# A long kernel's setup in another order: filter first, context after, vectors by matmul

**Profile.** How to read it: one execution, slowest core, us unless ns; L and a number is a source line. 1 busy time by engine, 2 the same in 40 slices (tenths; PEclk the granted TensorE clock), 3 DMA queues, 4 the chain that set the end, 5 groups by cost and what they waited for, 6 DMA issues and landing times. The chain is left out here.

```text
span 2504.6 us, 30818 instructions
## 1 busy us (share of the span) xinstructions
PE 2392.0 (96%) x10706; PEld 1956.5 (78%) x10706; DVE 1482.5 (59%) x2671; ACT 952.1 (38%) x1540; POOL 541.2 (22%) x588
## 2 busy tenths in 40 slices
PE   6889999999999997999999999999899999999997
PEld 4468888888888885787887887888678888888886
DVE  7568999989999897466666666665441221222121
ACT  4444444444444442333333333333442222222222
POOL 3211211212112120133433433433110000000000
PEclk9989999999999998999999999999899999999999
DMA  5721121111111113222222222222220110110111
GB/s 181 244 69 42 55 69 41 41 41 52 63 49 41 41 46 131 100 101 84 84 101 84 84 101 84 84 101 84 105 61 8 34 33 0 33 33 16 17 17 17
DMA packets 87745, 167.55 MB, mean 67 GB/s; under 512 B 13796, under 2 KB 14284, under 8 KB 87302
## 3 DMA queue, kind: packets, MB, share of 16 engines
q1 hardware_dynamic: 77958, 141.55, 16.4%
q0 software_dynamic: 9728, 25.24, 4.4%
HBM read 97.18 MB, written 66.28 MB: 65 GB/s over the span
## 5 line engine op out<-in xcount | busy, mean ns | idle before, releaser
L776 DVE TENSOR_TENSOR cf_hidl<-cf_up,cf_hidh 128x512 fp32r<-128x512 f32 x128 | 88.5, 692 | 536.9 <-ACT cf_hidh L765 536.9
L741 PE MATMUL bf_acc<-weights,bf_hidh 128*128 128x512 f32 x1024 | 340.5, 394 | 1.2 <-DVE weights L195 1.2
L741 PE MATMUL af_acc<-weights,af_hidh 128*128 128x512 f32 x1024 | 338.8, 392 | 0.0
L218 PE MATMUL bf_up<-bf_xTh,spectra 128*128 128x512 f32 x1024 | 317.4, 391 | 1.5 <-issue 1.5
L218 PE MATMUL af_up<-af_xTh,weights 128*128 128x512 f32 x1024 | 317.7, 392 | 0.0
L1032 DVE TENSOR_TENSOR a_ta<-a_ta,a_tb 128x512 f32<-128x512 f32 x288 | 229.1, 795 | 2.2
L218 PEld LDWEIGHTS bf_up<-bf_xTh,spectra 128*128 128x128 f32 x1024 | 193.5, 189 | 42.0 <-issue 1.8
L218 PEld LDWEIGHTS af_up<-af_xTh,weights 128*128 128x128 f32 x1024 | 193.5, 189 | 41.8
L741 PEld LDWEIGHTS bf_acc<-weights,bf_hidh 128*128 128x128 f32 x1024 | 192.4, 188 | 40.1 <-DVE weights L195 1.4
L741 PEld LDWEIGHTS af_acc<-weights,af_hidh 128*128 128x128 f32 x1024 | 192.4, 188 | 38.9
L776 DVE TENSOR_TENSOR bf_hidl<-bf_up,bf_hidh 128x512 fp32r<-128x512 f32 x128 | 87.8, 686 | 198.2 <-ACT bf_hidh L765 198.2
(11 more groups left out here) (166 smaller groups left out, 4077.7 us busy)
## 6 DMA issues: line engine op xcount, KB each, us to landing
y_mid<-tokens SPq DMA_DIRECT2D x32, 512.0 KB, 4.6
tokens<-y_mid SPq DMA_DIRECT2D x16, 1024.0 KB, 7.8
b_x<-in_x SPq DMA_DIRECT2D x16, 1024.0 KB, 5.5
out<-rk_u SPq DMA_DIRECT2D x16, 1024.0 KB, 4.3
tokens<-in_x SPq DMA_DIRECT2D x30, 512.0 KB, 7.1
tokens<-rows_by_rank SPq DMA_DIRECT2D x16, 512.0 KB, 4.3
weights_raw<-in_W SPq DMA_DIRECT2D x4, 1024.0 KB, 13.9
weights_raw<-in_W SPq DMA_DIRECT2D x8, 512.0 KB, 9.1
```

Of the source, the lines that this page charges most:

```text
L218: last = pe.matmul(out, a, b, start=(n == 0), stop=(n == len(pairs) - 1))
L741: last = pe.matmul(self.acc[t][:, :], a, b, start=(f == 0 and n == 0), stop=(f == self.nf - 1 and n == 2), skip_group_check=True)
L776: self.nc.vector.tensor_tensor(self.hid[1][:, f % 2, :], self.up[f % 2][:, :], self.hid[0][:, f % 2, :].bitcast(F32), ALU.subtract)\
```

**Starting point.**

| | before |
|---|---|
| median of three runs | 2506.38 us (2506.35 to 2507.56) |
| profiled execution, its own time | 2506.4 us |
| span in the profile | 2504.6 us |
| TensorE matmul busy | 2392.0 us (96%) |
| VectorE busy | 1482.5 us (59%) |
| ScalarE busy | 952.1 us (38%) |
| GpSimd busy | 541.2 us (22%) |
| mean granted clock | 0.983 |

**Computes.**

```python
z = z @ W_in + b_in                      # context, 16 x 77 rows
zn = _layernorm(z, g_ln, beta_ln)
h = jax.nn.silu(pe @ Wp1 + bp1) @ Wp2 + bp2      # filter, 1024 rows
window = jnp.exp(-jnp.arange(L) * jnp.exp(a[0]))
wfh = rfft(window[:, None] * h); fz = rfft(zn)
dcwhz = irfft(wfh * fz)[every second row]
xr = _ffn(x, g1, be1, W1a, b1a, W1b, b1b)   # layernorm(x)*g+be, silu(@W1+b1)@W2+b2, +x
y = _ffn(xr * dcwhz, g2, be2, W2a, b2a, W2b, b2b)
x = x + y
# second layer: scores, top half of the rows, gelu FFN of 2048, weighted add
```

**Patch.** Filter rows are computed ahead of the context tiles, and six of the twelve pieces are split beside the context. The filter's bias `bp2` and the context's bias `b_in` are added by one more matmul per tile (a constant of 1/32 over 64 partitions against the bias's high and low halves). ScalarE reads filter rows from PSUM and windows them; VectorE does both scale and shift of context rows; GpSimd keeps only the powers. The bias rows become columns by sixteen matmuls of one column, without DRAM. The wait for the swapped spectra moves from the start of `stage_a`'s VectorE program to the first multiplication that reads each part.

```diff
@@ TensorE, setup
-            for n in range(NH):
+            for n in range(NH - 2):
                 hidden(n)
-            ... ten context tiles, eight filter rows, be1 @ W1a, twelve spectra with be2 @ W2a between
+            for m in range(LT):
+                row(m)
+                if m < 2:
+                    hidden(NH - 2 + m)
+            for n in range(ZT):
+                z(n)
+            pe.wait_ge(s_wh, LT)
+            for n in range(RG):
+                spectrum(n)
+            for k in range(KC):
+                pe.wait_ge(s_w2a[k], 16)
+                bias_chunk(pe, bps, w2a[k], b_cols[1], k).then_inc(s_b, 1)
+            for n in range(RG, 2 * NP):
+                spectrum(n)
+            for k in range(KC):
+                m_w1.loaded(pe, k)
+                bias_chunk(pe, zps, m_w1.raw[:, k], be1c, k).then_inc(s_b, 1)
+            bias_to_column(0, bps[0])
+            bias_to_column(1, zps[0])
+            def row(m):          # z(n) in the same way
+                pe.matmul(out, mean[:, :], brow_split[:, 0, :], start=True, stop=False)
+                product(pe, out, [...], begun=True).then_inc(s_row, 1)
+            def bias_to_column(c, out):
+                pe.wait_ge(s_brow, 2 * c + 2)
+                for f in range(NF):
+                    at = slice(f % 4 * P, (f % 4 + 1) * P)
+                    last = pe.matmul(out[:, f:f + 1], wh[0:1, 2 * c + f // 4, at], ident[0:1, 0:1], start=True, ...)
@@ ScalarE, setup
+            def windowed(m):
+                nc.scalar.activation(wh[:, m % RB, :], row_ps[m % RP][:, :], ACT.Copy, scale=win_l[:, m:m + 1])
             for n in range(ZT):
                 z_hi(n)
+                if 3 <= n < 3 + RG // 2:
+                    piece_hi(2 * n - 6)
+                    piece_hi(2 * n - 5)
+            for n in range(RG):
+                g1_copy(n)
+                piece_hi(RG + n)
+                if n >= 2:
+                    m_w2.split_hi(act, n + 2)
             for k in range(KC):
                 m_w1.split_hi(act, k)
+                g1_copy(RG + k)
+            for f in range(4):
+                m_w2.split_hi(act, f)
+                if f < 2:
+                    g1_copy(RG + KC + f)
@@ VectorE, setup
-                nc.vector.tensor_tensor(z0[0:r, k, :], zps[k][0:r, :], vec["b_in"][0:r, :], ALU.add).then_inc(s_z0, 1)
-                nc.vector.bn_stats(stats[0:r, k, :], z0[0:r, k, :]).then_inc(s_zstat, 1)
+                nc.vector.bn_stats(stats[0:r, k, :], zps[k][0:r, :]).then_inc(s_zstat, 1)
+                nc.vector.scalar_tensor_tensor(z1[0:r, n % RZ, :], zps[k][0:r, :], mv[0:r, k, 0:1], vec["g_ln"][0:r, :],
+                                               ALU.subtract, ALU.mult).then_inc(s_zc, 1)
+                nc.vector.scalar_tensor_tensor(at, at, rstd[0:r, k:k + 1], vec["beta_ln"][0:r, :],
+                                               ALU.mult, ALU.add).then_inc(s_n, 1)
-                nc.vector.tensor_tensor(wh[:, m % RB, :], ps[m % R][:, :], bp2[:, :], ALU.add)
+            for n in range(ZT):
+                z_stats(n)
+                z_centre(n)
+                if n >= 1:
+                    z_lo(n - 1)
+                z_affine(n)
+                if 4 <= n < 4 + RG // 2:
+                    piece_lo(2 * n - 8)
+                    piece_lo(2 * n - 7)
@@ SyncE, setup: after the windowed rows are stored
+            for n in range(RG):
+                load_piece(n)
+            ... dft table, W2a, m_w2 parts 2 and 3
+            for n in range(ZT - 3):
+                store_z(n)
+            sp.wait_ge(s_mm, ZT)
+            m_w1.load(sp)
+            store_z(ZT - 3)
+            m_w2.load(sp, (0, 1))
+            store_z(ZT - 2)
+            for n in range(RG, 2 * NP):
+                load_piece(n)
+                if n == RG + 2:
+                    store_z(ZT - 1)
+            for q in range(NP // 2):
+                swap(sp, q)
@@ GpSimd, setup
-                nc.gpsimd.tensor_tensor(at, at, vec["g_ln"][0:r, :], ALU.mult).then_inc(s_gb, 1)
-                nc.gpsimd.tensor_tensor(at, at, vec["beta_ln"][0:r, :], ALU.add).then_inc(s_gb, 1)
@@ stage_a, VectorE
-            dve.wait_ge(s_g2, 96)
+                    if first and n == 0 and p % 2 == 0:
+                        dve.wait_ge(s_g2[p // 2], 32)
@@ stage_a, SyncE
-            sp.wait_ge(s_bst[1], 32)
-            sp.dma_start(b_bias[:, :], bias_dram[1].rearrange("(f p) -> p f", p=P), ...)
```

More of the change, by code:

```diff
@@ L61 @@
 RW = D + 2
+HALF = 32
+RP = 6
 class LayerNorm:
@@ L211, in passes, with product @@
     return ((a_hi, b_hi), (a_lo, b_hi), (a_hi, b_lo))
-def product(pe, out, terms):
+def product(pe, out, terms, begun=False):
     pairs = [p for t in terms for p in passes(*t)]
     for n, (a, b) in enumerate(pairs):
-        last = pe.matmul(out, a, b, start=(n == 0), stop=(n == len(pairs) - 1))
+        last = pe.matmul(out, a, b, start=(n == 0 and not begun), stop=(n == len(pairs) - 1))
     return last
@@ L310, in setup @@
         gh, gl, gin = (t[:, 0:3, :].rearrange("p k (a d) -> p (k a) d", d=D) for t in hp)
-        vec = {n: sb(n, [P, D]) for n in ("b_in", "g_ln", "beta_ln")}
+        vec = {n: sb(n, [P, D]) for n in ("g_ln", "beta_ln")}
         RZ = 3
-        z0 = sb("z0", [P, 2, D])
         zh = sb("zh", [P, RZ, D], F32R)
@@ L322, in setup @@
         zps = [ctx.enter_context(nc.psum_tensor(f"set_zps{n}", [P, D], F32)) for n in range(2)]
-        bias_row = [[z0[0:1, h, :] for h in range(2)], [vec[n][0:1, :] for n in ("b_in", "g_ln")]]
         bps = [ctx.enter_context(nc.psum_tensor(f"set_bps{n}", [P, D], F32)) for n in range(2)]
-        s_bp2 = sem("filter_bias_loaded")
+        row_ps = bps + ps
+        s_mean, s_brl, s_brh, s_brs = sem("mean_done"), sem("bias_rows_loaded"), sem("bias_rows_hi_done"), sem("bias_rows_split")
         s_in, s_vec = sem("filter_vectors_loaded"), sem("context_vectors_loaded")
@@ L341, in setup @@
         s_b, s_brow = sem("bias_chunk_done"), sem("bias_row_copied")
-        s_bcol, s_bout = sem("bias_column_loaded"), sem("bias_done")
-        bias_col = sb("bias_col", [P, NF])
+        s_bcol, s_bout = sem("bias_column_done"), sem("bias_done")
         assert nc.sbuf_base <= nc.sbuf_top - 1 * NT * D * 4
         block = ctx.enter_context(nc.Block())
-        HID = [(f, m) for f in range(KH) for m in range(L // 512)]
+        HID = [(f, m) for m in range(L // 512) for f in range(KH)]
         NH = len(HID)
@@ L373, in _ @@
             sp.dma_start(a_col[:, :], bcast(T["a"])).then_inc(s_in, 16)
+            m_wp2.load(sp)
+            for n, v in enumerate(("bp2", "b_in")):
+                sp.dma_start(brow[:, n, :], bcast(T[v], 2 * HALF)).then_inc(s_brl, 16)
             m_win.load(sp)
             m_ct.load(sp)
[L376 to L379, removed]
             m_dft.load(sp)
@@ L384, in _ @@
             m_inv.load(sp)
+            for n in vec:
+                sp.dma_start(vec[n][:, :], bcast(T[n])).then_inc(s_vec, 16)
             sp.dma_start(g1c[:, :], T["g1"]).then_inc(s_cols, 16)
@@ L394, in _, with load_piece, store_z @@
             sp.dma_start(gpad[PAD + L:GROWS, :], zero[0:tail, :]).then_inc(s_pad, 16)
-            for n in range(ZT):
+            for m in range(LT):
+                store_windowed(sp, m)
+            sp.wait_ge(s_pad, 32)
+            for n in range(RB):
+                sp.wait_ge(s_st[n], 16 * (LT // RB))
+            def load_piece(n):
+                ph, p = PC[n]
+                if n >= RG:
+                    sp.wait_ge(s_spec, n - RG + 1)
+                r = 2 * EDGES[p] + 2 - ph
+                sp.dma_start(gin[:, n % RG, :], gpad[r:r + 2 * P - 1:2, :]).then_inc(s_gin[n % RG], 16)
+            def store_z(n):
                 sp.wait_ge(s_zlo, n + 1)
@@ L399, in _ @@
                 sp.dma_start(zlo[n * P:n * P + r, :], zl[0:r, n % RZ, :].bitcast(F32)).then_inc(s_zst[n % RZ], 16)
+            for n in range(RG):
+                load_piece(n)
+            sp.wait_ge(s_flo, 1)
+            for ph, r in enumerate(ZPH):
+                sp.dma_start(fz[r:2 * r, ph, :].bitcast(F32), fz_lo[0:r, ph, :]).then_inc(s_fz, 16)
+                sp.dma_start(fz[2 * r:3 * r, ph, :].bitcast(F32), fz[0:r, ph, :].bitcast(F32)).then_inc(s_fz, 16)
+            for k in range(KC):
+                sp.dma_start(w2a[k], T["W2a"][k * P:(k + 1) * P, :]).then_inc(s_w2a[k], 16)
@@ L400, in _ @@
+            m_w2.load(sp, (2, 3))
+            for n in range(ZT - 3):
+                store_z(n)
             sp.wait_ge(s_mm, ZT)
             m_w1.load(sp)
[L402 to L428, removed]
@@ L478, in hidden, with context_hi @@
                   .then_inc(s_hhi, 1)
+            def context_hi(k):
+                m_win.split_hi(act, k)
+                m_ct.split_hi(act, k)
+            def windowed(m):
+                act.wait_ge(s_row, m + 1)
+                if m >= RB:
+                    act.wait_ge(s_st[m % RB], 16 * (m // RB))
```

(219 more changed lines are left out.)

106 lines of the change are left out of this document (20 added, 86 removed).

**Forecast.** The prediction took TensorE, busy 96% of the span, to bound the kernel, except in setup. Setup ending at about 122 instead of 129.1 us (7 us) and a handover some 3 us shorter gave 2496.4 us, range 2489 to 2502.5.

**Effect.** Run time went up by 0.68%.

The changed kernel took 2524.03 us (median of 4 runs, 2522.83 to 2526.6) against 2506.97 us before (4 runs, 2506.35 to 2509.49): ratio 1.0068, 95% interval [1.005, 1.0085]. It is slower by 17 us, outside the range I gave and on the other side of the old time.

What follows compares the result with a forecast made beforehand.

Steps and rivals of the forecast that it cites:

- Filter rows: Setup's start: hidden units and Wp2 split to about 28 us, then eight rows and two hidden tiles, 30 us, so 58.
- work laid under the context tiles: Setup: store and reload of filter rows and the splitting of six pieces were to lie under the context products.
- Context: Setup after filter rows: paced by VectorE, 3.2 us a tile, ten tiles and six piece splits, 36 us, so 94.
- The rest: Setup's end: six pieces, twelve spectrum copies, weight splits, bias rows, columns, low halves; about 122 instead of 129.1 us.
- The handover: From setup to layer-1 FFN products: some 3 us shorter, as the swapped-spectra wait leaves the transposes and context rows land sooner.
- The way to the slower side: Setup: context at 4.2 us a tile, w1, w2 and late pieces queueing, end past the old one; 2512 us; slower 0.04.

**Why the prediction was wrong.**

The forecast was 2496.4 us, faster by 10; the kernel took 2524.03 us, slower by 17 (1.0068 times, [1.005, 1.0085]). In the profiles 14.5 us of it stand at the start of the next stage: its first spectrum product begins at 157.8 us instead of 143.3.

**The main cause** of the loss against the old kernel is a tail of work behind the last piece of the filter: above all the bias rows `be1 @ W1a` and `be2 @ W2a` with the matmuls that make columns of them, and next to them the splits of the FFN weights W1a and W1b. The last piece of the filter is split at 126.7 us in both kernels, but the bias vector that ends setup is ready at 129.1 us before and at 147.2 us after. In the old order the first bias row filled a pause of TensorE and the second lay between spectra; in the new one TensorE does 8.2 us of them ahead of the last six spectra and 7.0 us behind, then the columns. With the bias work left out, the next stage began 9.8 us earlier (kernel 2512.2 us); with the two products only moved ahead, 6.2 us earlier (kernel 2520.82 us, whose interval still overlaps that of the changed kernel). Without bias work the next stage still began 4.8 us later than in the old kernel: the weight splits, with copies of spectra between them, end 10 us behind the last piece, and the old kernel did most of them among the pieces.

**Why the reorder did not pay for it.** The gain was to come from work laid under the context tiles. It was spent on three waits and gaps:

- The stores of the context tiles stood in one queue program behind 3 MB of weight loads. The three slots filled, and VectorE waited 7.6 us. With the loads put between the stores the wait was gone, the next stage began 7.4 us earlier and the kernel took 2517.6 us.
- The second six pieces were loaded behind 3 MB of W1a and W1b, and ScalarE and TensorE waited 9.0 and 8.9 us. With four pieces ahead of the weights the next stage began only 2.4 us earlier and the kernel took no less time (2524.88 us), as the last two pieces then cost 9.8 us of the same wait.
- The matmul that adds a bias read 64 partitions between matmuls of 128. A filter row took 4.03 us; with the bias spread over 128 partitions 3.63 us, and the next stage began 3.8 us earlier; the kernel time, 2523.05 us, does not show it clear of its spread.

With all four changed at once, the next stage began at 136.5 us, 21.3 us earlier than in the changed kernel and 6.8 earlier than in the old one, and the kernel took 2504.27 us, 0.9989 of before ([0.9979, 0.9998]). So the change as a whole, repaired in these four places, is ahead of the old kernel by 0.1%, and not by the 10 us of the forecast. How much of that the order gives, and how much the other parts of the change (which engine windows, scales and shifts, how biases are added), is not shown.

**The steps of the prediction, one by one.**

- Filter rows were to end at 58 us; they ended at 62.9. Sixteen matmuls at 0.23 us were counted for a row, 3.7 us. At the full clock sixteen of them do take 3.63 us; that the one of half height would cost 0.63 us in place of 0.23 was missed. The first row ran slower too, with TensorE fresh from a pause of 7.9 us: 6.6 us from its first matmul to what follows it.
- Context was to be paced by VectorE at 3.2 us a tile and to end at 94 us; it ended at 110.7. Against the forecast this step failed most, by 12 us over its length (47.8 us from the first context matmul instead of 36). The passes themselves were sized well (0.70, 0.18, 0.75, 0.68 and 0.75 us, 3.1 in all). The wait of 7.6 us for a store slot was not in the sum, because I looked at the engines and not at what stood ahead of the stores in the queue; another 3.6 us are the first tile's product, which VectorE must await. The first tiles were also not paced by VectorE: TensorE took 3.4 us for one, the half-height matmul among them, and VectorE waited 0.4 to 0.7 us for each.
- The rest (late pieces, spectra, weight splits, bias rows and columns) was to take 28 us, to 122; it took 36.5, to 147.2. I named the bias rows and columns as work behind, but gave the chain no length of its own: the loads of the late pieces behind the weights (9.0 us), then products, splits that wait for the products, copies and columns in a row. This step was 8.5 us short.
- The handover was to shorten by some 3 us, as the wait for the swapped spectra leaves the transposes and the rows of context land sooner. The sum came out, 14.2 to 10.6 us, but mostly by luck. 2.3 of the 3.6 us lie between the bias vector and the first normalisation of the next stage (3.8 us before, 1.5 after), which was not in the argument: the old kernel's SyncE was still issuing swaps of spectra until 130.9 us, 1.8 us behind that vector. From the normalisation to the first spectrum product only 1.3 us were saved (10.4 to 9.1), of which TensorE's wait for the rows of context gives 1.1 (3.97 to 2.86). The wait of 7.38 us for the swapped spectra had cost next to nothing: TensorE's second group of transposes started 3.6 us behind the first with it and 3.4 without.
- The way to the slower side that I named was context at 4.2 us a tile with weights and late pieces queueing behind one another, 2512 us. The queueing was there; the tail of bias work was not in it, and the slowdown was larger (17 us, not 6).

**What stays open.** Of the 16.5 us of span, 2.0 are not in setup. The second FFN's stage, from its first transpose to the first product of the third stage, took 776.2 us before, 779.3 in the changed kernel, 781.1 to 783.2 with each of the four edits alone, 779.8 with all four and 776.5 without the bias products. So a part of what the single edits gained in setup is lost again there, and with all four the 6.8 us by which the kernel is ahead of the old one at the start of `stage_a` are 3.7 us at its end (2504.27 us against 2507.99 of the old kernel beside it). TensorE waits there for VectorE's scores (longest wait 1.4 us before, 2.6 after), and the granted clock of the stretch of 4 us with one such wait reads 0.68. What makes the scores late in some of the kernels was not tried. Nor was another order in ScalarE's program: TensorE's wait of 8.9 us ended with a copy of a spectrum that ScalarE could have made before it waited for the late piece, and the first bias row stood behind that wait.

**What to carry to other kernels.**

When work is put in another order, follow the queue that issues the transfers as one more engine: write down what stands ahead of each store and load, and when the slot behind it is wanted. Then ask what is now last, since work that used to fill a pause costs its full length when the pause is gone or it is placed behind it. Give a small matmul that is added to a stream the height of its neighbours, where its operand can be spread so.

**What the runs showed of the hardware that was not expected.**

- One fp32r matmul over 64 partitions, set between ones over 128, took 0.63 us out of the stream; over 128 partitions 0.23 us (4.03 - 3.40 and 3.63 - 3.40, with 15 x 0.227 = 3.40).
- A queue full of weights holds back small transfers: issued behind 3 MB of weights, the 256 KB pieces took 9.5 us to land (median, transfers of 100 to 150 us of the changed kernel), longer than the 1 MB weights ahead of them; with four of the six issued ahead of the weights the median was 4.1 us.

```profile
weights_raw<-in_W1a SPq DMA_DIRECT2D x2, 1024.0 KB, 6.4
set_hidden_raw<-gpad SPq DMA_DIRECT2D x6, 256.0 KB, 9.5
```

Of other issuing engines the Trainium skill, "DMA: Bandwidth & Descriptors", section Issuing engines are not separate DMA queues, says that their transfers "will ultimately run on the same 16 DMA engines and interleave with each other". All these transfers were issued by SyncE, so no run here shows it.

- A pause of TensorE costs more than its length. In the changed kernel it paused 5.9 us ahead of the sixth context tile; the twelve products behind the pause took 4.79 us, where the same twelve take 3.05 at the full clock. Between 30 and 90 us the mean granted clock was 0.93 in that kernel and 1.00 with all four edits, where no pause in that stretch was longer than 0.9 us. It was low from 30 to 34 us (0.69), behind a pause of 7.9 us that both kernels have, and from 86 to 92 us (0.62). Busy time by stretch (stretch, TensorE, its weight loads, VectorE, ScalarE, GpSimd, clock), first with all four edits:

```profile
30.00:90.00 60.00, 57.66 (x250) 46.22 (x249) 38.00 (x65) 21.54 (x34) 8.92 (x24) 1.00 0.49 170
```

Then the changed kernel:

```profile
30.00:90.00 60.00, 54.07 (x202) 38.66 (x201) 25.98 (x43) 17.53 (x27) 6.72 (x18) 0.93 0.40 143
86.00:92.00 6.00, 6.00 (x15) 4.11 (x16) 5.66 (x10) 3.34 (x6) 0.73 (x2) 0.62 0.46 175
```

The Trainium skill, "TensorE: Matmul & The Clock Gate", section HAM oscillation — how this bites in real kernels, names pauses of TensorE as what costs it its full clock; the row of 86 to 92 us agrees.
